# Two pairs of back-to-back norms share one mean square; the products of a cross attention in another order

### What is the reference?

```python
def _layernorm(x, axis=-1, eps=1e-05):
    m = jnp.mean(x, axis=axis, keepdims=True)
    v = jnp.var(x, axis=axis, keepdims=True)
    return (x - m) / jnp.sqrt(v + eps)
...
def _L0_xattn_ref(x, latents, gamma_media, beta_media, gamma_lat, beta_lat, Wq, bq, Wkv, bkv, Wo, bo):
    ...
    xn = _layernorm(x, gamma_media, beta_media)
    ln = _layernorm(latents, gamma_lat, beta_lat)
    q = ln @ Wq + bq
    kv_input = jnp.concatenate([xn, ln], axis=1)
    kv = kv_input @ Wkv + bkv
    ...
    q = q * DH ** (-0.5)
    sim = jnp.einsum('bhid,bhjd->bhij', q, k)
    attn = jax.nn.softmax(sim, axis=-1)
    out = jnp.einsum('bhij,bhjd->bhid', attn, v)
    ...
    return out @ Wo + bo
...
def _L2_ffn_ref(x, ln1_w, ln2_w, wq, wk, wv, wo, router_w, w_gate, w_up, w_down):
    ...
    def _rmsnorm(x, w, eps=EPS):            # EPS = 1e-6
        xf = x.astype(jnp.float32)
        var = jnp.mean(xf * xf, axis=-1, keepdims=True)
        return (xf * jax.lax.rsqrt(var + eps)).astype(x.dtype) * w
    ...
    h = _rmsnorm(x, ln1_w)
    q = (h @ wq).reshape(B, S, H, HD)
    k = (h @ wk).reshape(B, S, KV, HD)
    v = (h @ wv).reshape(B, S, KV, HD)
    q, k = _rope(q, k)
    ...
x = _layernorm(x + _L0_attn_ref(x, ...), axis=-1)
x = _layernorm(x + _L0_xattn_ref(ctx_1024, x, ...), axis=-1)
...
x = _layernorm(x + _L2_xattn_ref(x, ctx_1024, ...), axis=-1)
x = _layernorm(x + _L2_ffn_ref(x, ...), axis=-1)
```

### Which lines change?

At both places the second norm's root is worked out from the first norm's mean square m. With xn = d / sqrt(m + e), the mean square of xn is m / (m + e), so d is multiplied by 1 / sqrt((1 + e2) m + e e2). `twin_norm_scalar` takes this root first, and `own_root_scalar` takes the layer norm's own root afterwards, which the residual still needs; the second pair of squares and of mean products is gone. The RMS norm's weight is multiplied into the five projection matrices, ahead of layer 7's attention. In the first cross attention the query products of the first half come before the transposes, the product of value and output weights comes between the halves, and the products with biases follow the first scores. The rotary stage uses other banks.

```diff
-        NORMS = ["ctx", "0", "lat", "1", "2", "3", "4", "5", "6", "7", "rms1", "rms2", "8", "inner", "9", "10", "11"]
+        NORMS = ["ctx", "lat", "0", "1", "2", "3", "4", "5", "6", "rms1", "7", "rms2", "8", "inner", "9", "10", "11"]
+        MEASURED = [tag for tag in NORMS if tag not in ("lat", "rms1")]
         def nth(tag, p):
             return 2 * NORMS.index(tag) + p + 1
+        def nv(tag, p):
+            return 2 * MEASURED.index(tag) + p + 1
...
+        def twin_norm_scalar(act, l, twin, twin_eps, twin_factor, twin_root, var_bank, bias=0.0, down=False, between=None):
+            unit = VAR_DOWN if down else 1.0
+            for p in range(2):
+                act.wait_ge(S("y_ready"), 2 * l + p + 1)
+                nc.scalar.activation(half(sq, p), bank(p), ACT.Square, bias=bias).then_inc(S("norm_sq"), 1)
+            if between:
+                between()
+            act.wait_ge(S("filled"), 11)
+            for p in range(2):
+                act.wait_ge(S("norm_var"), nv(str(l), p))
+                nc.scalar.activation(half(sq, p), bank(var_bank + p), ACT.Ln, bias=twin_eps, scale=unit * twin_factor).then_inc(S("norm_ln"), 1)
+                act.wait_ge(S("norm_ln"), nth(twin, p))
+                nc.scalar.activation(half(twin_root, p), half(sq, p), ACT.Exp, scale=-0.5).then_inc(S("norm_rstd"), 1)
+        def own_root_scalar(act, l, p, var_bank, down=False):
+            nc.scalar.activation(half(rstd, p), bank(var_bank + p), ACT.Ln, bias=eps_down if down else eps5,
+                                 scale=VAR_DOWN if down else 1.0).then_inc(S("norm_ln"), 1)
+            act.wait_ge(S("norm_ln"), nth(str(l), p))
+            return nc.scalar.activation(half(rstd, p), half(rstd, p), ACT.Exp, scale=-0.5)
...
-                    for first, names, signal in ((4, ("_wk", "_wkr"), "_kproj"), (0, ("_wq", "_wqr"), "_qproj")):
+                    for n, (names, signal) in enumerate(((("_wk", "_wkr"), "_kproj"), (("_wq", "_wqr"), "_qproj"))):
+                        if p and n == 0:
+                            pe.wait_ge(S("norm_ln"), nth("7", 1))
+                        if p and n == 1:
+                            wait("_rope_k", 2)
                         for k, name in enumerate(names):
-                            ins = mm(bank(first + 2 * k + p), W(t + name), half(qsrc, p), start=True, stop=True)
+                            ins = mm(bank(ROPED[p][n] + k), W(t + name), half(qsrc, p), start=True, stop=True)
                         ins.then_inc(R(t, signal), 1)
-                wait("_rope_k", 4)
+                wait("_rope_q", 2)
                 narrow_values_tensor(pe, t, qsrc, 6)
...
             wait("_kb0", GH)
             if rope:
+                wait("_rope_k", 4)
                 wait("_rope_q", 4)
+                wait_x(pe, 8)
...
+        ROPED = ((4, 6), (2, 4))
+        def narrow_rope_vector(dve, t, restore_x):
             wait = waits(dve, t)
             for p in range(2):
-                for k, (first, proj, part) in enumerate(((4, "_kproj", "_rope_k"), (0, "_qproj", "_rope_q"))):
+                for k, (proj, part) in enumerate((("_kproj", "_rope_k"), ("_qproj", "_rope_q"))):
                     wait(proj, p + 1)
                     for m, tab in enumerate(("cos", "sin")):
                         nc.vector.tensor_tensor(a_rope[:, k, m, p].rearrange("p (b t) -> p b t", b=HB),
-                                                bank(first + 2 * m + p).rearrange("p (b t) -> p b t", b=HB),
+                                                bank(ROPED[p][k] + m).rearrange("p (b t) -> p b t", b=HB),
                                                 W(tab).unsqueeze(1).to_broadcast([P, HB, P]), ALU.mult).then_inc(R(t, part), 1)
+                    if p == 0:
+                        restore_x(k)
...
             pe.wait_ge(S("norm_out"), 2)
             for h in range(XH):
-                ins = mm(ps[:, 6 + h // 4, (h % 4) * P:(h % 4 + 1) * P], W("x0_wv", h * P, P), W("x0_wo", h * P, P),
-                         start=True, stop=True, skip_group_check=True)
+                ins = mm(ps[:, 6, h:h + 1], W("x0_wk", h * P, P), W("x0_bq", h, 1), start=True, stop=True, skip_group_check=True)
             ins.then_inc(S("x0_mw"), 1)
-            wait_x(pe, 1, 0)
-            for h in range(XH):
-                ins = mm(ps[:, 0, h:h + 1], W("x0_wk", h * P, P), W("x0_bq", h, 1), start=True, stop=True, skip_group_check=True)
-            ins.then_inc(S("x0_mw"), 1)
-            norm_mean(pe, "lat", var_bank=2)
-            for h in range(XH):
-                mm(ps[:, 1, 0:1], W("x0_wo", h * P, P), W("x0_bv", h, 1), start=(h == 0), stop=(h == XH - 1), skip_group_check=True)
-            for k, t in enumerate(("x1", "x2")):
-                piece(pe, t + "_bv")
-                ins = mm(ps[:, 1, 1 + k:2 + k], W(t + "_wo"), W(t + "_bv"), start=True, stop=True, skip_group_check=True)
-            ins.then_inc(S("x0_mw"), 1)
-            pe.wait_ge(S("norm_out"), 4)
-            pe.wait_ge(S("x0_u"), 2)
-            pe.wait_ge(S("x0_m"), 2)
-            for b in range(B):
-                for s in range(2):
-                    ins = nc.tensor.transpose(ps[:, b // 2, (b % 2 * 2 + s) * P:(b % 2 * 2 + s + 1) * P], x_kv[:, b, s, :], ident)
-                ins.then_inc(S("x0_kvt"), 1)
-            for p in range(2):
-                for h in range(XH):
+            def x_project(p, heads):
+                pe.wait_ge(S("norm_out"), 3 + p)
+                for h in heads:
                     n = XH * p + h
                     if n >= 4:
                         pe.wait_ge(S(f"x0_q{n % 2}"), n // 2 - 1)
                     mm(bank(4 + n % 4), x_m[:, h, :], x_kv[:, HB * p:HB * (p + 1), 1, :], start=True, stop=True).then_inc(S("x0_qmm"), 1)
+            def x_turn_inputs(p):
+                for b in range(HB * p, HB * (p + 1)):
+                    for s in range(2):
+                        ins = nc.tensor.transpose(ps[:, b // 2 % 2, (b % 2 * 2 + s) * P:(b % 2 * 2 + s + 1) * P], x_kv[:, b, s, :], ident)
+                    ins.then_inc(S("x0_kvt"), 1)
+            pe.wait_ge(S("x0_m"), 2)
+            x_project(0, range(XH))
+            wait_x(pe, 1)
+            x_turn_inputs(0)
+            for p in range(2):
+                pe.wait_ge(S("norm_ln"), nth("0", p))
+            for h in range(XH):
+                ins = mm(ps[:, 2 + h // 4, (h % 4) * P:(h % 4 + 1) * P], W("x0_wv", h * P, P), W("x0_wo", h * P, P),
+                         start=True, stop=True, skip_group_check=True)
+            ins.then_inc(S("x0_mw"), 1)
+            x_project(1, range(XH // 2))
+            pe.wait_ge(S("x0_kvt_sb"), 2)
+            x_turn_inputs(1)
+            x_project(1, range(XH // 2, XH))
+            pe.wait_ge(S("x0_u"), 1)
...
             x_scores(0, 0, 0)
             x_scores(0, 1, 0)
+            for h in range(XH):
+                mm(ps[:, 6, 0:1], W("x0_wo", h * P, P), W("x0_bv", h, 1), start=(h == 0), stop=(h == XH - 1), skip_group_check=True)
+            for k, t in enumerate(("x1", "x2")):
+                piece(pe, t + "_bv")
+                ins = mm(ps[:, 6, 1 + k:2 + k], W(t + "_wo"), W(t + "_bv"), start=True, stop=True, skip_group_check=True)
+            ins.then_inc(S("x0_mw"), 1)
+            pe.wait_ge(S("x0_u"), 2)
...
-            residual_norm_tensor(pe, 7)
-            fill(12, 6)
-            norm_mean(pe, "rms1")
+            norm_mean(pe, "7", var_bank=2)
+            fill(6, 6)
...
-            folded_norm_scalar(act, 0, down=True, var_bank=2)
             def qk_weights():
                 act.wait_ge(S("x0_mw"), 1)
                 A_(x_m.rearrange("p h d -> p (h d)"), ps[:, 4:6, :].rearrange("p a c -> p (a c)"), ACT.Copy,
                    scale=P ** -0.5).then_inc(S("x0_m"), 1)
-            norm_scalar(act, "lat", src=xT, var_bank=2, ready=lambda p: wait_x(act, 1, p), between=qk_weights)
-            act.wait_ge(S("x0_mw"), 3)
-            A_(x_c, ps[:, 0, 0:XH], ACT.Copy, scale=P ** -0.5).then_inc(S("x0_m"), 1)
+            twin_norm_scalar(act, 0, "lat", eps_lat, 1.0 + EPS, sq, 2, down=True, between=qk_weights)
+            act.wait_ge(S("x0_mw"), 2)
+            A_(x_c, ps[:, 6, 0:XH], ACT.Copy, scale=P ** -0.5).then_inc(S("x0_m"), 1)
             act.wait_ge(S("x0_m"), 2)
             for n in range(0, 2 * XH, 2):
                 h, p = n % XH, n // XH
                 act.wait_ge(S("x0_qmm"), n + 1)
                 A_(half(x_q[:, h, :], p), bank(4 + n % 4), ACT.Identity, bias=x_c[:, h:h + 1]).then_inc(S("x0_q0"), 1)
+                if n in (0, 2):
+                    own_root_scalar(act, 0, n // 2, 2, down=True).then_inc(S("norm_rstd"), 1)
...
-            folded_norm_scalar(act, 7, bo[:, 2:3])
-            wait_x(act, 8)
-            norm_scalar(act, "rms1", eps6, xT)
+            twin_norm_scalar(act, 7, "rms1", eps_rms, 1.0 + 1e-6, hsum, 2, bias=bo[:, 2:3])
+            for p in range(2):
```

(94 more changed lines are left out.)

### Where does the old version spend its time?

One profiled execution on the slowest core, in us unless ns is written; L12 is line 12 of the kernel. 1 busy time (PEld: TensorE's weight loads), 2 busy tenths in 40 slices (PEclk: granted clock), 3 DMA queues, 4 the chain that ended last, 5 costly groups with the idle time before them and its releaser, 6 DMA issues.

```text
span 989.0 us, 15417 instructions
## 1 busy us (share of the span) xinstructions
PE 908.0 (92%) x5251; PEld 572.4 (58%) x5271; DVE 672.0 (68%) x1114; ACT 557.2 (56%) x969; POOL 181.8 (18%) x155
## 2 busy tenths in 40 slices
PE   9989998999899878989899967999899999999997
PEld 5566645665545533436545635776246777777775
DVE  4566627777779568568658853532547988888896
ACT  5356624556545444466456531332476888888886
POOL 0111022332000000000020006332301333334430
PEclk9999999999999998999999999999999999999999
DMA  9000000101000000000000052302107978888872
GB/s 352 1 1 0 0 8 25 45 19 62 1 2 1 2 0 1 0 1 2 1 1 2 2 236 65 103 23 62 43 1 178 231 224 222 223 227 227 227 213 71
DMA packets 27747, 76.77 MB, mean 78 GB/s; under 512 B 4464, under 2 KB 10864, under 8 KB 27264
## 3 DMA queue, kind: packets, MB, share of 16 engines
q1 hardware_dynamic: 26448, 73.50, 25.7%
q0 software_dynamic: 1248, 2.57, 0.8%
HBM read 72.31 MB, written 5.27 MB: 78 GB/s over the span
## 4 chain that ended last, share of the span: by engine, by line
PE 67%; DVE 16%; ACT 9%; issue 6%; DMA 2%; SPq 0%; POOL 0%; DVEq 0%; another core or an unknown queue 0%; ACTq 0%; POOLq 0%
PE ps L698 10%; PE ps L700 9%; PE ps L699 9%; PE ps L547 4%; PE ps L539 3%; PE ps L1053 3%; PE ps L564 2%; PE ps L558 2%; PE ps L1069 2%; PE ps L211 2%; ACT arena L1705 2%; PE ps L1353 2%; ACT rstd L229 2%; ACT rstd L232 1%; DVE arena L671 1%
## 5 line engine op out<-in xcount | busy, mean ns | idle before, releaser
L698 PE MATMUL ps<-parts 128*128 128x512 f32 x416 | 177.8, 427 | 7.1 <-DVE parts L912 3.4
L700 PE MATMUL ps<-parts 128*128 128x512 f32 x416 | 163.4, 393 | 0.0
L699 PE MATMUL ps<-parts 128*128 128x512 f32 x416 | 163.2, 392 | 0.0
L728 ACT ACTIVATE parts<-ps 128x512 fp32r<-128x512 f32 x192 | 114.9, 598 | 62.7 <-PE ps L700 33.6
L732 DVE TENSOR_TENSOR parts<-ps,parts 128x512 fp32r<-128x512 f32 x192 | 131.1, 683 | 1.0 <-ACT parts L728 0.9
L2252 DVE TENSOR_TENSOR ps<-ps,arena 128x512 f32<-128x512 f32 x156 | 109.2, 700 | 24.6 <-DVE parts L732 13.5
L698 PEld LDWEIGHTS ps<-parts 128*128 128x128 f32 x416 | 77.9, 187 | 63.4 <-DVE ps L2252 31.2
L1851 ACT ACTIVATE ps<-ps 128x512 f32<-128x512 f32 x156 | 90.8, 582 | 13.6 <-PE ps L700 2.8
L716 POOL TENSOR_TENSOR parts<-ring,zeros 128x1024 fp32r<-128x1024 f32 (+2 forms) x36 | 50.9, 1422 | 241.8 <-PE ps L700 189.4
L700 PEld LDWEIGHTS ps<-parts 128*128 128x128 f32 x416 | 78.1, 188 | 17.9
L252 PE MATMUL ps<-zeros 128*128 128x512 bf16 x289 | 74.8, 411 | 10.2 <-issue 6.1
(11 more groups left out here) (422 smaller groups left out, 1417.9 us busy)
## 6 DMA issues: line engine op xcount, KB each, us to landing
arena<-m_comb SPq DMA_DIRECT2D x156, 256.0 KB, 4.1
ring<-m_in SPq DMA_DIRECT2D x20, 512.0 KB, 5.5
arena<-m_in SPq DMA_DIRECT2D x4, 1408.0 KB
pack<-pack_in SPq DMA_DIRECT2D x1, 2058.5 KB, 10.6
ring<-m_up_in SPq DMA_DIRECT2D x8, 256.0 KB, 2.6
slots_x<-empty_in SPq DMA_DIRECT2D x1, 1491.6 KB, 6.7
pack<-pack_in SPq DMA_DIRECT2D x1, 1185.0 KB, 14.8
pack<-pack_in SPq DMA_DIRECT2D x1, 1149.5 KB, 12.5
```

The lines of the kernel that those rows point to most:

```text
L698: nc.tensor.matmul(dst, w_high, x_high, start=start, stop=False, skip_group_check=True)
L699: nc.tensor.matmul(dst, w_high, x_low, start=False, stop=False, skip_group_check=True)
L700: return nc.tensor.matmul(dst, w_low, x_high, start=False, stop=stop, skip_group_check=True)
L728: nc.scalar.activation(m_hh[0:rows, p], ps[0:rows, src, :], ACT.Copy).then_inc(R(t, "_hh"), 1)
```

### How long did it take before?

| | before |
|---|---|
| median of 3 (lowest, highest) | 988.45 us (987.16, 988.88) |
| profiled execution, its own time | 990.82 us |
| its span in the trace | 989.0 us |
| mean granted TensorE clock | 0.98 |
| PE busy | 908.0 us, 92% |
| VectorE (DVE) busy | 672.0 us, 68% |
| ScalarE (ACT) busy | 557.2 us, 56% |
| GpSimd (POOL) busy | 181.8 us, 18% |
| share of the chain that ended last: PE, DVE, ACT, issue | 67%, 16%, 9%, 6% |

### Did it help?

The kernel now needs 0.61% less time.

| | before | after |
|---|---|---|
| median (runs; lowest, highest) | 988.23 us (20; 985.35, 993.42) | 982.80 us (20; 976.46, 991.20) |
| ratio, 95% interval | | 0.9939 (0.992 to 0.9957) |
| profiled execution, its span | 990.82 us, 989.0 us | 984.61 us, 982.8 us |
| mean granted TensorE clock of that execution | 0.980 | 0.979 |

A forecast was written before the change was run, and what follows sets the result against it. The prediction took both places to be bounded by a serial chain through the engines, not by any engine's throughput or transfers. Its terms, -5.3 - 5.2 + 1.4 = -9.1 us, gave 979.3 us, with a range of 976.0 to 983.5.

The forecast's parts named there:

- The second place: Layer 7's norm to the projections: their input multiply starts right after the first root, 5.3 us sooner, all of it kept.
- The first place: First cross attention: query products start at about 23.4 and scores near 42.9 instead of 48.10, so 5.2 us sooner.
- a stall at the first products that would go: First cross attention: TensorE's 14.9 us of query products would shrink by their initial stall, helping TensorE end near 42.0.
- 1.4 us given back by the bias products behind the first scores: First cross attention: bias products, about 2.4 us, and four small additions delay the first normalisation and first turn by 1.4 us.
- Fewer zeros and new gaps could bring TensorE's clock down where the products run, for about 1001 us: Query products and projections: a lower granted clock would double their 14.9 and about 7 us; slower kernel given chance 0.03.
- What leaves the chain should leave the time.: Both places: nothing there waits for a transfer, so time removed from the serial chain comes off the kernel's time.

### Why was the prediction right in its direction and in the sum of its two stages, and 3.5 us off in its time?

The forecast was 979.3 us, with a range of 976.0 to 983.5, and 982.80 us were measured, near its upper end. The main cause of the measured outcome is that a second norm chain (multiply, squares, mean product, Ln, Exp) left the path at two places, after layer 0 and after layer 7. The traces put 3.8 us on the first place (35.56 to 31.72 us from the mean product of layer 0's norm to the first turn of the softmax) and 5.3 us on the second (82.45 to 77.18 us from layer 7's norm to the norm before the routing). That is 9.1 us, the sum that was forecast. At equal granted clock, against runs of the kernel before on the same chip, the kernel with the first place alone was 3.2 +- 0.8 us faster and with the second alone 4.3 +- 0.8 us. With both it was 7.7 +- 0.4 us faster over all runs. Over all runs each place alone showed less, 2.8 +- 0.7 and 3.9 +- 0.7 us, but there most runs of the kernel before come from other chips.

- *The second place: the multiply would start right after the first root, 5.3 us sooner, and all of it would be kept through the attention.* Right: 5.3 us, and the projections' 7.10 us ran without a stall between the two other roots and the restored x.
- *The first place: scores 5.2 us sooner.* It was 4.7 us once the stage's own earlier start (0.46 us in that trace) is taken off. The query products began early enough, at 22.70 us. But the forecast took part of the 14.9 us that they had needed for a stall at the first products that would go, and it didn't: they took 15.68 us (8.80, 3.44 and 3.44). The first ones ran while TensorE's granted clock was at its lower level for 3.4 us, 0.50 from 24 to 26 us, and in the kernel before the clock was there for as long, 0.50 from 32 to 34 us, over the last transposes and the first products.
- *1.4 us given back by the bias products behind the first scores.* The direction was right, the term too large: the bias products kept TensorE 2.14 us behind the scores and not 2.4, and from the scores' start to the first turn it took 7.52 us instead of 6.63, 0.9 us more. The four additions that follow those products took 0.35 us together. The two errors, 0.5 us each, cancelled, and that was luck.
- *Fewer zeros and new gaps could bring TensorE's clock down where the products run, for about 1001 us.* Not so: the projections took the same 7.10 us as before, and of the query products only the first ran at the lower level, for 3.4 us as told above, in both kernels. But the mean clock of the whole kernel was lower, 0.9786 against 0.9809. At 7.4 us per 0.01 that is 1.7 us of the time.
- *"What leaves the chain should leave the time."* This is the step that failed. It assumed that the rest of the kernel goes on as it was. Three things came in between. The last layer's loop, untouched by the diff, became 1.1 us longer: one step of its sixteen took 1.59 us instead of 1.48, and 1.83 in the first of the eight turns, because VectorE's program ahead of it is two instructions longer. With two one-column memsets put into the kernel before, the same step became slow there too, and with thirty more in the kernel after it was fast again. Ahead of that loop VectorE waited for a transfer that it had not waited for before, 0.54 us in one trace, of which 0.3 us remained at the loop's start. And the granted clock was lower more often.

The sum closes: 9.1 us from the two stages, less 1.1 us in the loop and 0.3 us for the transfer, is 7.7 us, and 7.7 +- 0.4 us were measured at equal clock; less 1.7 us for the clock it is 6.0 us, and the means differ by 6.0 us. So close a fit is partly chance: the gap at equal clock is 8.6 us at a clock of 0.985 and 7.0 us at 0.975, if each kernel has a slope of its own.

Three things are open. Why the changed kernel meets the lower clock more often isn't known. In the traces the slow stretches between 270 and 400 us come and go, in both kernels, and cost 5.3 us when all are there (104.8 against 101.6 us and 60.1 against 58.0 us). Near 700 us the traces differ too: from the mean product of a norm near 690 us to that near 720 us both traces of before took 34.1 us, and the three of after 34.3, 35.1 and 35.2 us, with the granted clock at its lower level for 3.4 us in the first three and 6.8 us in the last two. The trace with the first place alone has the 34.1 us, and those with the second place alone, with two memsets in before and with thirty in after have 35.1 to 35.2 us. No run here varies what TensorE does before these stretches.

The second is why the transfer in the last layer came late. It did with the second place changed and not with the first alone, where the first twelve steps took 16.10 us, as in the kernel before. The third is the unit in which VectorE's instructions are supplied. The slow step in the kernel before with two memsets, and its absence in the kernel after with thirty, show that the place in the program counts, not how large the unit is. Nor is it shown why the two memsets cost the kernel before 2.5 +- 0.9 us, more than the 1.1 us of the loop.

TensorE's granted clock changed the time of one kernel from run to run by more than the whole change: the kernel after took 976.46 us at a clock of 0.986 and 991.0 us at 0.970. The Trainium skill's page "TensorE: Matmul & The Clock Gate", Part 1: The HAM clock gate, says that the point where the clock changes differs between runs of one kernel. The traces agree and show more than a shift, as whole slow stretches come and go: the granted clock was 0.83 between 380 and 400 us in one execution and 1.00 in another of the same kernel.

For the slow step in the loop, the Trainium skill's page "Advanced Engine Details and Errata", ISA Cache, says that an engine other than TensorE holds its instructions in two lines of 256 instructions. One late instruction in a turn, at a fixed place, would suit a line's border inside the loop. No run here shows where such a border lies.

### What carries over to other kernels?

Where a norm directly follows a norm, its root can be had from the first norm's mean square. What goes from the path is the chain: 5.3 us at layer 7, where squares, mean product, Ln, Exp and a multiply went and nothing took their place, and 3.8 us in the cross attention, where TensorE's products set the length once they had started. When a change moves a few us in a kernel of a millisecond, compare the lengths of stretches in several traces, and the times at equal granted clock, before believing a difference of medians. When untouched code has changed its length, look at its steps one by one: a loop whose one step in sixteen is 0.11 us longer, at the same place in each turn, points to where the loop lies in the program, and a few idle instructions ahead of it test that.

### What did the runs show of the hardware that was not expected?

- The place of a loop in VectorE's program matters: two instructions more, far ahead of it (near 490 us, with the loop past 770 us), made one instruction in each turn 0.11 us late, and 0.35 us late in the first turn. Thirty more took that away.
- A kernel on one core had at least two patterns of the granted clock in code that is the same: the stretch from the norm near 240 to that near 340 us took 104.8 or 101.6 us, and the next 60.1 or 58.0 us, with the clock in the kernel after at 0.91, 0.94 and 0.83 or at 1.00.
- The first query products ran while the clock was at its lower level for 3.4 us, in both kernels. Starting them 9 us earlier, and ahead of the transposes, moved that stretch with them and didn't take it away.
